# AdaLN transformer layer on 8 cores: scale and shift weights laid out by groups of 512 columns, input normalised by groups, first two Q/K tiles accumulated by groups

**Trace summary.** How to read it: one execution, slowest core, us unless ns; L and a number is a source line. 1 busy time by engine, 2 the same in 40 slices (tenths; PEclk the granted TensorE clock), 3 DMA queues, 4 the chain that set the end, 5 groups by cost and what they waited for, 6 DMA issues and landing times.

```text
span 3312.8 us, 48529 instructions; the slowest of 8 cores (3262.1 to 3312.8 us)
## 1 busy us (share of the span) xinstructions
PE 3113.5 (94%) x19068; PEld 1792.5 (54%) x19068; DVE 1782.1 (54%) x1780; ACT 1336.8 (40%) x1462; POOL 153.4 (5%) x224
## 2 busy tenths in 40 slices
PE   6899999999999987699988899999999998889999
PEld 3234444444588876554433344444444443778888
DVE  4753232324122132554665886667667687988851
ACT  2343231423256555554666655555554502011100
POOL 0000000000000000000001101002002010000000
PEclk9889888999999998899999999999999999989999
DMA  9789584959799999465988889779979772775854
GB/s 320 257 270 298 197 278 141 339 197 336 247 292 294 295 302 310 140 207 215 325 296 298 283 259 305 232 242 311 298 246 317 244 285 88 261 243 195 277 185 145
DMA packets 195136, 850.70 MB, mean 257 GB/s; under 512 B 15968, under 2 KB 73312, under 8 KB 114400
## 3 DMA queue, kind: packets, MB, share of 16 engines
q1 hardware_dynamic: 97552, 680.06, 62.8%
q10 hardware_dynamic: 73360, 83.63, 9.2%
q0 software_dynamic: 24000, 83.90, 6.6%
HBM read 746.87 MB, written 100.66 MB: 256 GB/s over the span
## 4 chain that ended last, share of the span: by engine, by line
PE 66%; DMA 12%; DVE 7%; DVEq 5%; ACT 5%; issue 4%; ACTq 2%; SPq 0%; POOL 0%; POOLq 0%
PE PS L1321 23%; PE PS L1133 21%; PE PS L1383 7%; PE PS L1281 6%; DMA AR<-wuP 4%; PE PS L1331 3%; DMA AR<-wdP 2%; PE PS L1164 2%; DMA AR<-wmP 2%; PE PS L1099 2%; DMA AR<-wP 2%; ACTq L822 1%; ACT AR L782 1%; DVEq L1974 1%; ACT AR L967 1%
## 5 line engine op out<-in xcount | busy, mean ns | idle before, releaser
L1321 PE MATMUL PS<-AR 128*128 128x512 bf16 x4096 | 914.4, 382 | 1.8 <-ACT AR L934 1.8
L1133 PE MATMUL PS<-AR 128*128 128x512 bf16 x3072 | 706.8, 395 | 11.7 <-ACT AR L851 8.5
L1321 PEld LDWEIGHTS PS<-AR 128*128 128x128 bf16 (+1 forms) x4096 | 403.4, 99 | 534.3 <-issue 86.4
L1133 PEld LDWEIGHTS PS<-AR 128*128 128x128 bf16 x3072 | 309.6, 101 | 407.5 <-issue 124.6
L1383 PE MATMUL PS<-AR 128*128 128x256 bf16 x4096 | 461.9, 277 | 29.7 <-DVE AR L1900 17.7
L782 ACT ACTIVATE AR<-AR 128x2048 f32<-128x2048 f32 x192 | 381.2, 1986 | 237.7 <-DMA AR<-wgP 158.4
L1482 DVE TENSOR_TENSOR AR<-AR 128x2048 bf16<-128x2048 f32 x80 | 186.1, 2327 | 519.4 <-ACT AR L777 519.4
L1383 PEld LDWEIGHTS PS<-AR 128*128 128x128 fp8e4 x4096 | 405.6, 99 | 85.4 <-issue 33.6
L967 ACT ACTIVATE AR<-AR,ppt 128x2048 int16<-128x2048 f32 x192 | 376.9, 1990 | 67.3 <-DMA AR<-wgP 35.8
L1164 PE MATMUL PS<-AR 128*128 128x256 bf16 x3072 | 349.5, 276 | 0.0
L1281 PE MATMUL PS<-AR 128*128 128x512 bf16 x1536 | 335.9, 380 | 1.3 <-ACT AR L934 1.3
(11 more groups left out here) (170 smaller groups left out, 2268.8 us busy)
## 6 DMA issues: line engine op xcount, KB each, us to landing
AR<-wgP SPq DMA_DIRECT2D x128, 1024.0 KB, 9.6
AR<-wuP SPq DMA_DIRECT2D x128, 1024.0 KB, 10.7
AR<-wdP SPq DMA_DIRECT2D x128, 1024.0 KB, 8.9
AR<-wmP SPq DMA_DIRECT2D x96, 1024.0 KB, 10.8
AR<-wP SPq DMA_DIRECT2D x80, 1024.0 KB, 9.7
AR<-tD SPq DMA_DIRECT2D x64, 1024.0 KB, 6.1
AR<-uscr ACTq DMA_DIRECT2D x12, 2048.0 KB, 25.0
tD<-AR POOLq DMA_DIRECT2D x64, 256.0 KB, 9.8
```

Of the source, the lines that this page charges most:

```text
L1133: mm = t.matmul(bank, wt[:, ci * 128:(ci + 1) * 128], mv[:, ci * 1024 + half * 512:ci * 1024 + half * 512 + 512], start=(k == 0), stop=(k ...
L1321: mm = t.matmul(bank[:, :], w[:, ci * 128:(ci + 1) * 128], H2Q[h][:, ci * 512:(ci + 1) * 512], start=(ci == 0), stop=(ci == 15))
```

**Timings so far.**

- time, median of 3 runs: 3296.23 us (3292.39 to 3304.11)
- the profiled execution, its own time: 3314.37 us
- its span (slowest core; all cores 3262.1 to 3312.8): 3312.8 us
- PE busy over the span: 3113.5 us (94%)
- DVE, ACT busy: 1782.1 us (54%), 1336.8 us (40%)
- the chain that ended last: PE 66%, DMA 12%, DVE 7%
- ACT scaling one block of x (L844): 1149 ns
- 0 to 40 us: PE 28.07 us busy, granted clock 1.00, DMA share 0.96
- 80 to 120 us: PE 32.99, clock 0.78, DMA share 0.75
- 120 to 160 us: PE 35.91, clock 0.94, DMA share 0.96
- 160 to 200 us: PE 30.92, clock 0.71, DMA share 0.47
- 200 to 240 us: PE 40.00, clock 1.00, DMA share 1.01
- DMA of one piece of wmP, issue to landing: 10.8 us (median of 96)

**Task.**

```python
mod = (silu(c) @ wmod).reshape(1, 6, 1, 2048)       # sa, ca, ga, sb, cb, gb
h = layernorm(x) * (1 + ca) + sa                    # ca is the scale, sa the shift
q, k, v = h @ Wq.T, h @ Wk.T, h @ Wv.T              # then attention over heads, @ Wo.T + bo
x = x + ga * attention(h)
h = layernorm(x) * (1 + cb) + sb
x = x + gb * ffn(h)                                 # ternary weights, 8-bit activations, Hadamard
```

**Modification.** The 32 pieces of scale and shift are laid out anew: piece `8g + q` holds the scale's columns of group `g` (512 of the 2048), four `ci` of them, for q = 0 to 3, and piece `8g + 4 + q` the same of the shift. The Q/K tiles 0 and 1 stand in the ring behind the first and the second group of eight pieces. `gemv` on the DVE takes a piece in four operations of 512 columns, and `gemv_row` as many matmuls as before for a piece, into one bank. Scale and shift of a group are turned by themselves (`scale_sum`, `shift_turn`, `group_final`), and x is normalised, scaled, shifted and split four blocks at a time. `proj_part` accumulates group g's share of the first two Q/K tiles in four banks, between the groups' shift matmuls. The DVE needs only its first four pieces before the statistics. The sums, the bytes and the number of matmuls of the first two tiles are the same. Left out of the diff below: the numbers of semaphore waits that follow from the new counts.

```diff
--- before
+++ after
@@ -121,8 +121,8 @@
-    PACC = arena(160, 2048)
-    CROW = arena(168, 2048)[0:1, :]
+    PACC = [arena(192, 512), arena(194, 512)]
+    CROW = [arena(196, 512)[0:1, :], arena(198, 512)[0:1, :]]
...
@@ -363,7 +362,9 @@
             return LEAD + (n - NA) // 2, (n - NA) % 2
         return NB + n - NAB, 1
 
-    ring_order = [("G", i) for i in range(32)] + [("W", 0), ("W", 1)]
+    ring_order = [("G", i) for i in range(8)] + [("W", 0)]
+    ring_order += [("G", i) for i in range(8, 16)] + [("W", 1)]
+    ring_order += [("G", i) for i in range(16, 32)]
     nm = 0
     for s in range(32):
         ring_order.append(("W", s + 2))
@@ -421,6 +422,8 @@
             return wP[j * 128:(j + 1) * 128, :]
         if kind == "G":
             r = GVEC[i // 16] * 16 + i % 16
+            if i < 32:
+                r = (16 if i % 8 < 4 else 0) + 4 * (i // 8) + i % 4
             return wmP[r * 128:(r + 1) * 128, :]
         if kind == "F":
             fk, k = ftiles[i]
@@ -572,10 +575,10 @@
                 q.wait_ge(mean_done, pi + 1)
             elif pk == "F":
                 q.wait_ge(clip_done, pi + 1)
-            elif pi < 16:
-                q.wait_ge(gemv_done, pi + 1)
+            elif pi < 32 and pi % 8 < 4:
+                q.wait_ge(gemv_done, 4 * (pi // 8) + pi % 8 + 1)
             elif pi < 32:
-                q.wait_ge(gemvp_done, pi - 15)
+                q.wait_ge(gemvp_done, 4 * (pi // 8) + pi % 8 - 3)
             else:
                 q.wait_ge(gemv_done, pi - 15)
 
@@ -768,11 +771,7 @@
                 s_.wait_ge(v_done, 4 * ((w - 36) // 2) + 4)
             elif w >= 4:
                 s_.wait_ge(proj_done, 2 * (w - 4) + 2)
-            elif w == 0:
-                s_.wait_ge(mvsum_done, 1)
-            elif w == 1:
-                s_.wait_ge(mvsum_done, 2)
-            else:
+            elif w >= 2:
                 s_.wait_ge(hlo_done, 16)
             s_.activation(whi(w), ring_slot("W", w), AF.Copy).then_inc(whi_done, 1)
 
@@ -837,20 +836,21 @@
                 e = ebuf(sm_j(i, par, hb))
                 s_.activation(e, e, AF.Exp, scale=SCALE).then_inc(smexp_done, 1)
 
-        s_.wait_ge(mv_ready, 1)
-        for ci in range(16):
-            xc = X[:, ci * 1024:(ci + 1) * 1024]
-            s_.wait_ge(xn_done, ci + 1)
-            s_.activation(xc, xc, AF.Copy, scale=mvec[:, 16 + ci:17 + ci]).then_inc(xs_done, 1)
-        w_hi(0)
-        s_.wait_ge(gemvp_done, 16)
-        s_.activation(CROW[:, 0:1024], PS[0:1, 2048:3072], AF.Copy).then_inc(crow_a, 1)
-        s_.wait_ge(mv_ready, 2)
-        for ci in range(16):
-            s_.wait_ge(xs_done, ci + 1)
-            s_.activation(HHI[:, ci * 1024:(ci + 1) * 1024], X[:, ci * 1024:(ci + 1) * 1024],
-                          AF.Identity, bias=mvec[:, ci:ci + 1], scale=1.0).then_inc(hhi_done, 1)
-        w_hi(1)
+        for g in range(4):
+            s_.wait_ge(mv_ready, 2 * g + 1)
+            for ci in range(4 * g, 4 * g + 4):
+                xc = X[:, ci * 1024:(ci + 1) * 1024]
+                s_.wait_ge(xn_done, ci + 1)
+                s_.activation(xc, xc, AF.Copy, scale=mvec[:, 16 + ci:17 + ci]).then_inc(xs_done, 1)
+            s_.wait_ge(gemvp_done, 4 * g + 4)
+            s_.activation(CROW[g % 2], pbk[4 + g % 2][0:1, :], AF.Copy).then_inc(crow_a, 1)
+            if g < 2:
+                w_hi(g)
+            s_.wait_ge(mv_ready, 2 * g + 2)
+            for ci in range(4 * g, 4 * g + 4):
+                s_.wait_ge(xs_done, ci + 1)
+                s_.activation(HHI[:, ci * 1024:(ci + 1) * 1024], X[:, ci * 1024:(ci + 1) * 1024],
+                              AF.Identity, bias=mvec[:, ci:ci + 1], scale=1.0).then_inc(hhi_done, 1)
         m = 0
         for s in range(32):
             w_hi(s + 2)
...
@@ -1080,31 +1080,37 @@
             mm.then_inc(stat_mm, 1)
 
         def mv_sum(v, acc):
-            t.wait_ge(gemv_done, 16 if v == 0 else 16 * v)
-            if v >= 2:
-                t.wait_ge(mv_ready, v - 1)
-            else:
-                t.wait_ge(stat_read, 1)
-            bank = pbk[0] if v == 0 else pbk[6 + v % 2]
+            t.wait_ge(gemv_done, 16 * v)
+            t.wait_ge(mv_ready, v + 5)
             for jb in range(16):
-                mm = t.matmul(bank[:, jb:jb + 1], acc[:, jb * 128:(jb + 1) * 128],
+                mm = t.matmul(pbk[6 + v % 2][:, jb:jb + 1], acc[:, jb * 128:(jb + 1) * 128],
                               ones128[:, 0:1], start=True, stop=True)
             mm.then_inc(mvsum_done, 1)
 
-        def gemv_row(i):
-            ci = i - 16
-            ring_wait(t, "G", i)
-            w = ring_slot("G", i)
-            for nb in range(4):
-                mm = t.matmul(pbk[4 + nb][0:1, :], cfm[:, ci:ci + 1],
-                              w[:, nb * 512:(nb + 1) * 512], start=(ci == 0), stop=(ci == 15))
+        def scale_sum(g):
+            t.wait_ge(gemv_done, 4 * g + 4)
+            for jb in range(4):
+                mm = t.matmul(pbk[6][:, 4 * g + jb:4 * g + jb + 1],
+                              PACC[g % 2][:, jb * 128:(jb + 1) * 128],
+                              ones128[:, 0:1], start=True, stop=True)
+            mm.then_inc(mvsum_done, 1)
+
+        def gemv_row(g, q):
+            ring_wait(t, "G", 8 * g + 4 + q)
+            w = ring_slot("G", 8 * g + 4 + q)
+            if q == 0 and g >= 2:
+                t.wait_ge(crow_a, g - 1)
+            for x in range(4):
+                ci = 4 * q + x
+                mm = t.matmul(pbk[4 + g % 2][0:1, :], cfm[:, ci:ci + 1],
+                              w[:, x * 512:(x + 1) * 512], start=(ci == 0), stop=(ci == 15))
             mm.then_inc(gemvp_done, 1)
 
-        def mv_turn():
-            t.wait_ge(crow_a, 1)
-            t.wait_ge(crow_v, 1)
-            for jb in range(16):
-                mm = t.matmul(pbk[1][:, jb:jb + 1], CROW[:, jb * 128:(jb + 1) * 128],
+        def shift_turn(g):
+            t.wait_ge(crow_a, g + 1)
+            for jb in range(4):
+                mm = t.matmul(pbk[7][:, 4 * g + jb:4 * g + jb + 1],
+                              CROW[g % 2][:, jb * 128:(jb + 1) * 128],
                               ones128[0:1, 0:1], start=True, stop=True)
             mm.then_inc(mvsum_done, 1)
 
@@ -1113,36 +1119,64 @@
             if ci % 4 == 0:
                 t.wait_ge(x_ld[ci // 4], 16)
             stats_mm(ci)
-        mv_sum(0, PACC)
         t.wait_ge(silu_c, 1)
-        for i in range(16, 32):
-            gemv_row(i)
-        mv_turn()
-
-        def proj(w, half, bank, first=False):
+
+        def proj(w, half, bank):
             k = 0
-            for wt, mv in ((whi(w), HHI), (whi(w), HLO), (wlo(w), HHI)):
-                if k == 16:
-                    if first:
-                        t.wait_ge(hlo_done, 16)
+            for wt, q in ((whi(w), 0), (whi(w), 1), (wlo(w), 0)):
                 if k == 32:
                     t.wait_ge(wlo_done, w + 1)
                 for ci in range(16):
-                    if first and k < 16:
-                        t.wait_ge(hhi_done, ci + 1)
                     mm = t.matmul(bank, wt[:, ci * 128:(ci + 1) * 128],
-                                  mv[:, ci * 1024 + half * 512:ci * 1024 + half * 512 + 512],
+                                  (HHI, HLO)[q][:, ci * 1024 + half * 512:ci * 1024 + half * 512 + 512],
                                   start=(k == 0), stop=(k == 47))
                     k += 1
             return mm
 
-        for s in range(32):
+        def proj_part(w, half, g):
+            bank = pbk[2 * w + half]
+            for x, (wt, q) in enumerate(((whi(w), 0), (wlo(w), 0), (whi(w), 1))):
+                for ci in range(4 * g, 4 * g + 4):
+                    if q == 0:
+                        t.wait_ge(hhi_done, ci + 1)
+                    else:
+                        t.wait_ge(hlo_done, ci + 1)
+                    mm = t.matmul(bank, wt[:, ci * 128:(ci + 1) * 128],
+                                  (HHI, HLO)[q][:, ci * 1024 + half * 512:ci * 1024 + half * 512 + 512],
+                                  start=(x == 0 and ci == 0), stop=(x == 2 and ci == 15))
+            return mm
+
+        for g in range(4):
+            for q in range(4):
+                gemv_row(g, q)
+                if q == 1:
+                    scale_sum(g)
+            shift_turn(g)
+            if g == 0:
+                t.wait_ge(stat_read, 1)
+                t.wait_ge(wlo_done, 1)
+                for half in range(2):
+                    proj_part(0, half, 0)
+            elif g == 1:
+                for half in range(2):
+                    proj_part(0, half, 1)
+                t.wait_ge(wlo_done, 2)
+                for gg in range(2):
+                    for half in range(2):
+                        proj_part(1, half, gg)
+            else:
+                for w in range(2):
+                    for half in range(2):
+                        mm = proj_part(w, half, g)
+                        if g == 3:
```

(92 more changed lines are left out.)

**After the run.** Run time went up by 0.72%.

The changed kernel took 3324.48 us (median of 18 executions, lowest 3310.42) against 3305.11 us (18, lowest 3290.28) of the kernel before; the ratio is 1.0072, 95% interval 1.0055 to 1.0088, which is 24 us slower (18 to 29).

A forecast was written before the change was run, and what follows sets the result against it. No single engine was taken as the limit: TensorE, DVE, ACT and the ring wait for each other before gapless Q/K matmuls. Tile 2 6 us later plus some 6 us for short bursts gave about +12 us: 3308 us, range 3286 to 3328.

The forecast's parts named there:

- The head start: DVE statistics before the Q/K tiles: start moves from 82 us to the end of TensorE's sums at 69 us, 13 us earlier.
- What stays behind the last remainder: First two Q/K tiles: only about 40 of 192 matmuls follow the last remainder, 9 us instead of 38.5, saving 30 us.
- The stop of the loads: Ring: tile 0 holds a slot until its split, so the next group's loads stand still near 85 to 104 us.
- the end of the two tiles: Copying out the banks of Q/K tiles 0 and 1 before tile 2: the forecast has no term for it.
- the chain of groups: Four DVE, ACT and turn rounds instead of one: groups end near 111, 143, 181 and 213 us, tile 2 near 222.
- the clock: TensorE's partial products: after idling about 20 us, short bursts may run slower and cost some 6 us more.
- the DVE's twelve scale pieces: DVE path before the last remainder: twelve gemv pieces added, at least 28 us, more in pieces of 512.
- The other side: Neighbouring groups' DVE and ACT work overlaps shift matmuls better: each group 6 us shorter, about 3284 us; chance of faster 0.19.

**Why the prediction was right in direction and too small in size.**

**The direction, slower, was right; the size was half.** The forecast had tile 2 (the third Q/K tile, from which on nothing is changed) starting 6 us later than before, at 222 us, and added 6 us for a low TensorE clock: 3308 us in all, +12 us. Measured was a ratio of 1.0072 (1.0055 to 1.0088), +24 us, with tile 2 starting at 235.7 us in the mean of the cores (237.8 us on the slowest) where it had started at 218 us, and the next stage 20 us later.

**The main cause of the slowdown** is that TensorE waits longer before tile 2. Between its sums and tile 2 it waited 47.8 us in the mean, where it had waited 31.5 us, while its matmuls filled 117.8 and 117.5 us of the stretch. With ACT copying the finished banks out earlier, 6.9 us came back. With the scale put back in front of everything and, in TensorE's queue, each group's shift rows and turn placed ahead of the partial products of the group before, 18 us came back and the kernel ran at 0.9967 (0.9936 to 0.9999) of the time before.

**The head start was right.** The statistics on the DVE were forecast 13 us earlier and came 13.7 us earlier (70.86 instead of 84.51 us; the 82 us that the forecast started from is where the last scale piece begins).

**What stays behind the last remainder was right.** Forecast were 9 us instead of 38.5 us for the first two tiles; measured were 10.4 us, from 220.5 to 230.9 us.

**The stop of the loads was right.** They were to stand still near 85 to 104 us, as tile 0 holds its slot of the ring; the DMA share was 0.34 from 86 to 101 us and 0.07 from 101 to 108 us.

**First step that failed: nothing was charged for the end of the two tiles.** All four PSUM banks of the Q/K tiles now fill at the same moment. Before, tile 0's banks were copied out while tile 1 ran. Now ACT copies them after it has split weight tile 3, which lands at 235.2 us, and TensorE stands 6.9 us (5.1 to 7.1 us on the eight cores). With the copies put ahead of that split alone, the wait vanished and tile 2 started 6.9 us earlier.

**Second step that failed: the chain of groups was undersized by 7.5 us.** The forecast had the groups' remainders end at 111, 143, 181 and 213 us; they ended at 111.6, 148.3, 187.4 and 220.5 us on the slowest core. Most of it came in group 1, where the DVE waited 5.2 us for a piece of the ring that took 9.3 us from issue (123.8 us) to landing and could be issued only when the row before it had freed its slot; the forecast did not name such a wait. With 1.4 us more behind the last remainder, the steps add up: 222 + 7.5 + 1.4 + 6.9 = 237.8 us.

**Third: the clock.** The forecast charged 6 us to the short bursts of matmuls. The bursts did run at a low clock: 45 of the last 48 partial products took 12.1 us at a granted clock of 0.82, where at 0.219 us each they take 9.9. But the kernel before paid for a low clock elsewhere, in its scale turn (7.0 us for 32 matmuls, now 4.2) and at the start of its tiles (granted clock 0.63 from 177 to 185 us), and up to tile 2 the two kernels' matmuls fill the same time (117.8 and 117.5 us). What is added comes behind the last wait: the 96 matmuls of tile 2 took 22.9 us in the mean, 20.7 us before, so 2 us of the forecast's 6.

**The cause behind the chain was named wrongly.** The forecast put the DVE's twelve scale pieces between the groups, at least 28 us, first among what is added. With three of four of their operations left out, 29 us of DVE work less by an estimate from their 0.8 us each, tile 2 came only 3.5 us earlier; with the scale put back whole in front of everything, tile 2 came 5 us later, and the DVE waited 21.6 and 16.3 us for TensorE.

**What holds the chain is TensorE's order and the ring's, together.** A group is rows of the shift (the matmuls that make it), its turn, a wait for ACT and DVE, partial products, and only then the rows of the next group, whose result the other engines need. The order alone is shown where the scale stood in front: with the rows and turn of the next group placed ahead of the partial products, tile 2 started at 217.3 us instead of 240.5 us, the same matmuls in another order. In the changed kernel itself the same new order gave back 7 us only, as TensorE then waited 11.9 and 13.0 us for weight pieces. That the slots held by tiles 0 and 1 until they are split, and the scale pieces between the groups, keep the ring from running ahead is argued from these waits; how much is due to which of the two was not tried apart. So of the 18 us by which tile 2 is late, 7 are shown to be the banks' and the other 11 the chain's, but the two are not independent: with the scale in front and the new order, the wait for the banks fell to 0 to 4.3 us without a copy being moved. The new order together with the earlier copies was not tried.

The Trainium skill, page "PSUM — Partial Sum Buffer", section "Engine vs sequencer instructions", says that matmuls "start and complete in program order". The traces agree: with the partial products left out of the queue ahead of it, and whole tiles behind all groups instead, the row of matmuls for group 2 began at 152.75 us instead of 164.03 us.

**The other side, as the forecast put it,** was that neighbouring groups overlap better than it followed them, 3284 us. In the changed kernel that did not happen, as each group's rows stood behind the products of the group before; the kernel with the new order and the scale in front, at 0.9967, went that way.

**Open.** That kernel starts tile 2 about where the kernel before does (217.3 and 218 us), and the value stage too (855.6 and 856.3 us, medians), and is still timed a little faster, with an interval that ends at 0.9999; where those few us come from, if they are real, was not looked into.

**What to carry to other kernels.**

When a serial preparation is cut into groups so that a later engine can start early, write down each engine's queue for two neighbouring groups and ask what stands ahead of the instruction that the other engines wait for: here it was the next group's rows, behind products that nobody needed yet. Put the work that feeds the round trip first and the work that only fills time second, and expect little from it while the pieces it needs come late (7 us here with the scale pieces between the groups, 23 us without them). Then check the two ends: who frees the banks when all partial sums finish at once, and whether a tile that waits in the ring for its turn blocks the pieces behind it.

**What the runs showed of the hardware.**

A DVE `scalar_tensor_tensor` of 512 columns in f32 took 751 ns where one of 2048 took 2352 ns, so a piece in four operations cost 3.3 us with the gaps between them (eight in 6.60 us) instead of 2.35 us.
